# Filling block-diagonal attention operands by DMA copies instead of quadrant-wise VectorE and ScalarE instructions

## The edit

The operand's free axis goes from (token, column) to (group of four tokens, column, token in group), so that a run of 128 values, 256 bytes, is contiguous on both sides. q and v are kept in a matching order. ScalarE makes one 128x1024 high half and VectorE one low half, in plain tiles, and SyncE copies each into the diagonal blocks with four DMA copies, 16 per tile. Stationary operands are then read with a step of four values. The row store and the table loads keep to the same queue, in a new order.

```diff
-        diag = diag_words.bitcast(F16).rearrange("p (s t m) -> p s t m", s=2, m=P)
+        diag = diag_words.bitcast(F16).rearrange("p (s b m i) -> p s b m i", s=2, m=P, i=TI)
+        q_lo, v_lo = (x.bitcast(F16)[:, 0:D] for x in (qT, kvT))
 ...
+            def place(part, src, done):
+                for r in range(G):
+                    q = slice(32 * r, 32 * r + 32)
+                    sp.dma_start(diag[q, part, :, q, :], src[q, :].rearrange("p (b e) -> p b e", b=TB))\
+                        .then_inc(S[done], 16)
+            def place_q(count, freed=None):
+                sp.wait_ge(S["q_hi"], count)
+                if freed is not None:
+                    sp.wait_ge(S["ctx_ps"], freed)
+                place(0, d_hi, "dqh_in")
+                sp.wait_ge(S["q_lo"], count)
+                place(1, q_lo, "dql_in")
+            def place_v(count):
+                sp.wait_ge(S["v_hi"], count)
+                place(0, d_hi, "dvh_in")
+                sp.wait_ge(S["v_lo"], count)
+                place(1, v_lo, "dvl_in")
 ...
             def step(i, s, last):
                 j = 3 * i + s
+                now, then, rows = held(j + 1), held(j + 2), held(2 * j)
+                sp.wait_ge(S["scores"], now)
+                place_v(now)
+                if not (isinstance(j, int) and j == 0):
+                    sp.wait_ge(S["fev"], rows)
+                    sp.dma_start(out[bass.ds(P * (j - 1), P), :], h_buf[(s + 2) % 3]).then_inc(S["row_out"], 16)
+                if not (last and s == 2):
+                    place_q(then, now)
                 if s != 1 and not last:
                     q = 2 * i + (2 if s == 0 else 3)
                     sp.wait_ge(S["sv_done"], q)
                     load_tok(q)
-                if not (isinstance(j, int) and j == 0):
-                    sp.wait_ge(S["fev"], 2 * j)
-                    sp.dma_start(out[bass.ds(P * (j - 1), P), :], h_buf[(s + 2) % 3]).then_inc(S["row_out"], 16)
 ...
-            def diag_lo(src, hi_sem, lo_sem, n, quadrants=range(G)):
-                for r in quadrants:
-                    q = slice(32 * r, 32 * r + 32)
-                    dve.wait_ge(S[hi_sem], G * n + r + 1)
-                    ins = v.tensor_tensor(diag[q, 1, :, q], src[q, :].rearrange("p (t b) -> p t b", b=32),
-                                          diag[q, 0, :, q], ALU.subtract)
-                if r == G - 1:
-                    ins.then_inc(S[lo_sem], 1)
+            def low_q(n):
+                dve.wait_ge(S["q_hi"], n + 1)
+                v.tensor_tensor(q_lo, qT, d_hi[:, :], ALU.subtract).then_inc(S["q_lo"], 1)
+            def low_v(n):
+                dve.wait_ge(S["v_hi"], n + 1)
+                v.tensor_tensor(v_lo, kvT, d_hi[:, :], ALU.subtract).then_inc(S["v_lo"], 1)
 ...
+            def high_q(n):
+                act.wait_ge(S["biased"], 3 * n + 1)
+                if not (isinstance(n, int) and n == 0):
+                    act.wait_ge(S["dvh_in"], 16 * G * n)
+                a.activation(d_hi[:, :], qT, ACT.Copy).then_inc(S["q_hi"], 1)
+            def high_v(n):
+                act.wait_ge(S["biased"], 3 * n + 3)
+                act.wait_ge(S["dqh_in"], 16 * G * (n + 1))
+                a.activation(d_hi[:, :], kvT, ACT.Copy).then_inc(S["v_hi"], 1)
 ...
-                pe.wait_ge(S["dq_lo"], j + 1)
+                pe.wait_ge(S["dqh_in"], 16 * G * (j + 1))
+                pe.wait_ge(S["dql_in"], 16 * G * (j + 1))
 ...
-                        ins = t.matmul(ps_s[:, 32 * tt:32 * tt + 32], diag[:, x, tt, :], kT2[:, y, 32 * tt:32 * tt + 32],
+                        ins = t.matmul(ps_s[:, 32 * tt:32 * tt + 32], diag[:, x, tt // TI, :, tt % TI], kT2[:, y, 32 * tt:32 * tt + 32],
 ...
-                pe.wait_ge(S["dv_lo"], j + 1)
+                pe.wait_ge(S["dvh_in"], 16 * G * (j + 1))
+                pe.wait_ge(S["dvl_in"], 16 * G * (j + 1))
```

More of the change, by code:

```diff
@@ L41 @@
 SHIFT = 2
+TI = 4
+TB = TQ // TI
 NTILE = 3 * NIT
@@ L76, in build_kernel @@
         biasT = sb("biasT", [P, 3, 32], F32)
+        bias_rep = sb("bias_rep", [P, 2, 32, TI], F32)
+        d_hi = sb("d_hi", [P, D], F16)
         idx_all = sb("idx_all", [P, NIT], U32)
         idx_now = sb("idx_now", [P, 1], U32)
-        ssq = sb("ssq", [P, 4, KC], F32)
-        root = sb("root", [P, 4, KC], F32)
         amax = sb("amax", [P, 6], F32)
@@ L94, in build_kernel @@
         smax = sb("smax", [P, 32], F32)
-        ssum = sb("ssum", [P, 32], F32)
-        srec = sb("srec", [P, 32], F32)
-        moe = sb("moe", [P, 96], F32)
+        ssum = smax
+        srec = ssum
+        moe = sb("moe", [P, 58], F32)
         midx = sb("midx", [P, 8], U32)
         hsf = sb("hsf", [P, NL], F32)
+        ssq, root = (hsf[:, 32 * i:32 * i + 32].rearrange("p (n k) -> p n k", n=4) for i in range(2))
         hs2 = sb("hs2", [P, 2, NL], F16)
@@ L172, in build_kernel @@
         sv_done tokgen_ps h_tok stat1 rstd1 xn1 x1t_ps x1_hi x1_lo
-        proj evac biased k_hi k_lo dq_hi dq_lo dv_hi dv_lo
+        proj evac biased k_hi k_lo q_hi q_lo v_hi v_lo dqh_in dql_in dvh_in dvl_in
         scores smax_d ssub sexp ssum_d srec_d pnorm pT_d p_hi p_lo
@@ L205, in load_tok, with held @@
                 sp.dma_start(c_in, craw[bass.ds(q, 1), :, :].rearrange("a p e -> p (a e)")).then_inc(S["c_in"], 16)
+            def place(part, src, done):
[15 more added lines that the diff above has]
+                place(1, v_lo, "dvl_in")
+            def held(x):
+                return x if isinstance(x, int) else sp.snap(x)
             load_tok(0)
@@ L210, in _ @@
             load_tok(1)
+            sp.wait_ge(S["diag0"], 1)
+            place_q(1)
             def step(i, s, last):
                 j = 3 * i + s
+                now, then, rows = held(j + 1), held(j + 2), held(2 * j)
[6 more added lines that the diff above has]
+                    place_q(then, now)
                 if s != 1 and not last:
@@ L496, in evac @@
             def evac(n, u):
-                dst = (qT, kvT, kvT)[u // 2].rearrange("p (t b) -> p b t", b=32)[:, 16 * (u % 2):16 * (u % 2) + 16, :]
+                w, heads = u // 2, slice(16 * (u % 2), 16 * (u % 2) + 16)
                 dve.wait_ge(S["proj"], 6 * n + u + 1)
-                v.transpose(dst, pj[u % 2][:, :].rearrange("p (b t) -> p b t", t=32)).then_inc(S["evac"], 1)
+                if w == 1:
+                    dst = kvT.rearrange("p (t b) -> p b t", b=32)[:, heads, :]
+                    src = pj[u % 2][:, :].rearrange("p (b t) -> p b t", t=32)
+                else:
+                    dst = (qT, None, kvT)[w].rearrange("p (c b i) -> p b c i", b=32, i=TI)[:, heads, :, :]
+                    src = pj[u % 2][:, :].rearrange("p (b c i) -> p b c i", c=TB, i=TI)
@@ L502, in add_bias @@
+                v.transpose(dst, src).then_inc(S["evac"], 1)
             def add_bias(n, w):
-                t3 = (qT, kvT, kvT)[w].rearrange("p (t b) -> p t b", b=32)
                 dve.wait_ge(S["evac"], 6 * n + 2 * w + 2)
-                v.scalar_tensor_tensor(t3, t3, QKV_DOWN, biasT[:, w, :][:, None, :].broadcast_to([P, 32, 32]),
-                                       ALU.mult, ALU.add).then_inc(S["biased"], 1)
-            def diag_lo(src, hi_sem, lo_sem, n, quadrants=range(G)):
-                for r in quadrants:
-                    q = slice(32 * r, 32 * r + 32)
-                    dve.wait_ge(S[hi_sem], G * n + r + 1)
-                    ins = v.tensor_tensor(diag[q, 1, :, q], src[q, :].rearrange("p (t b) -> p t b", b=32),
-                                          diag[q, 0, :, q], ALU.subtract)
-                if r == G - 1:
-                    ins.then_inc(S[lo_sem], 1)
+                if w == 1:
+                    t3 = kvT.rearrange("p (t b) -> p t b", b=32)
+                    b3 = biasT[:, w, :][:, None, :].broadcast_to([P, 32, 32])
+                else:
+                    t3 = (qT, None, kvT)[w].rearrange("p (c e) -> p c e", c=TB)
+                    b3 = bias_rep[:, w // 2, :, :].rearrange("p b i -> p (b i)")[:, None, :].broadcast_to([P, TB, 32 * TI])
@@ L517, in first_norm @@
+                v.scalar_tensor_tensor(t3, t3, QKV_DOWN, b3, ALU.mult, ALU.add).then_inc(S["biased"], 1)
+            def low_q(n):
[4 more added lines that the diff above has]
+                v.tensor_tensor(v_lo, kvT, d_hi[:, :], ALU.subtract).then_inc(S["v_lo"], 1)
             def first_norm(n, slot, kind, q):
@@ L563, in scale_weight @@
                 scale_of(n)
-                if n < 3:
+                if n == 1:
                     ins = v.tensor_scalar(biasT[:, n, :], biasT[:, n, :], up[:, n:n + 1], X_SCALE * QKV_DOWN,
                                           ALU.mult, ALU.mult)
+                elif n < 3:
+                    ins = v.tensor_scalar(bias_rep[:, n // 2, :, :], biasT[:, n, :][:, :, None].broadcast_to([P, 32, TI]),
+                                          up[:, n:n + 1], X_SCALE * QKV_DOWN, ALU.mult, ALU.mult)
                 else:
@@ L605, in _ @@
```

(25 more changed lines are left out.)

## What the kernel has to compute

```python
h = _L0_tok_ref(A_abslog, A_phase, x, 1024)            # 2 * Re(einsum('chn,hnl->chl', C, exp(dtA * t)))
h = concatenate([h, _L0_txt_ref(x_txt, orig_table, new_table)], axis=1)
# attention, on the layer-normed h: q, k, v = (hn @ w.T + b).reshape(B, S, 32, 32)
scores = einsum("bshd,bstd->bsht", q, k) / sqrt(32)
probs = softmax(scores, axis=-1)
h = h + einsum("bsht,bstd->bshd", probs, v).reshape(B, S, E)
# ffn, on the layer-normed h: base matrix plus top-2 of 8 LoRA experts of rank 8
h = h + (xf @ W_base.T + _moe_lora(xf, gate_W, A, B))
```

## Baseline

| what | value |
|---|---|
| profiled execution's span | 2823.4 us |
| median of three runs | 2818.72 us |
| TensorE matmuls busy | 2538.1 us (90%) |
| VectorE busy | 2233.1 us (79%) |
| ScalarE busy | 798.2 us (28%) |
| GpSimd busy | 612.6 us (22%) |
| DMA, hardware queue | 18432 packets, 51.89 MB, 4.9% of 16 engines |
| chain that ended last | VectorE 42%, TensorE 36%, issue 14%, ScalarE 7% |

### Profiler output for the unedited kernel

One profiled execution on the slowest core, in us unless ns is written; L12 is line 12 of the kernel. 1 busy time (PEld: TensorE's weight loads), 2 busy tenths in 40 slices (PEclk: granted clock), 3 DMA queues, 4 the chain that ended last, 5 costly groups with the idle time before them and its releaser, 6 DMA issues.

```text
span 2823.4 us, 50067 instructions
## 1 busy us (share of the span) xinstructions
PE 2538.1 (90%) x21104; PEld 1333.3 (47%) x21104; DVE 2233.1 (79%) x2820; ACT 798.2 (28%) x903; POOL 612.6 (22%) x485
## 2 busy tenths in 40 slices
PE   1469999999999999999999999999999999999995
PEld 0135545445544545454454545554454554445553
DVE  6878888787878878787887778878777887878775
ACT  4632323222222222232323222222223232222321
POOL 3331312222122222212222131222213122221200
PEclk9789999999999999999999999999999999999997
DMA  4200000000000000000000000000000000000000
GB/s 200 99 4 19 19 19 11 19 19 9 19 19 19 11 9 26 12 19 19 19 11 9 26 11 19 11 19 19 9 27 11 19 11 19 19 9 19 16 9 16
DMA packets 20933, 63.42 MB, mean 22 GB/s; under 512 B 2817, under 2 KB 11137, under 8 KB 19585
## 3 DMA queue, kind: packets, MB, share of 16 engines
q1 hardware_dynamic: 18432, 51.89, 4.9%
q0 software_dynamic: 2304, 8.39, 0.9%
HBM read 32.75 MB, written 27.53 MB: 21 GB/s over the span
## 4 chain that ended last, share of the span: by engine, by line
DVE 42%; PE 36%; issue 14%; ACT 7%; POOL 1%; DVEq 0%; DMA 0%; POOLq 0%; ACTq 0%
PE pj L881 23%; DVE area L512 17%; DVE area L500 5%; PE ps_s L924 4%; PE ps_c L941 4%; DVE area L493 2%; DVE area L662 2%; DVE area L649 2%; DVE smax L647 2%; DVE ssum L651 2%; ACT area L824 2%; PE ps_t L875 2%; ACT area L784 2%; ACT area L831 2%; PE pj L980 1%
## 5 line engine op out<-in xcount | busy, mean ns | idle before, releaser
L881 PE MATMUL pj<-area 128*128 128x512 f16 x9216 | 2051.6, 381 | 122.7 <-DVE area L500 91.7
L881 PEld LDWEIGHTS pj<-area 128*128 128x128 f16 x9216 | 886.0, 98 | 1194.4 <-DVE area L500 110.1
L512 DVE TENSOR_TENSOR area<-area 32x1024 f16<-32x1024 f32 x384 | 592.9, 1544 | 4.7
L336 POOL TENSOR_TENSOR area<-area,srec 128x1024 f32<-128x1024 f32 x48 | 135.3, 2819 | 1324.5 <-DVE srec L655 1324.5
L789 ACT ACTIVATE area<-area 32x1024 f16<-32x1024 f32 x384 | 403.1, 1050 | 7.0
L500 DVE STREAM_TRANSPOSE area<-pj 128x512 f32<-128x512 f32 x288 | 307.0, 1067 | 86.0 <-PE pj L881 83.6
L293 POOL TENSOR_SCALAR rs<-mv 128x1 f32<-128x1 f32 x96 | 53.5, 557 | 742.1 <-DVE mv L484 742.0
L784 ACT ACTIVATE area<-ps_t 128x1024 f16<-128x1024 f32 x96 | 98.2, 1023 | 348.4 <-PE ps_t L875 347.3
L834 ACT ACTIVATE area<-area 128x1024 f16<-128x1024 f32 x47 | 49.7, 1057 | 499.3 <-DVE area L505 499.3
L505 DVE SCALAR_TENSOR_TENSOR area<-area,biasT 128x1024 f32<-128x1024 f32 x144 | 177.1, 1230 | 5.2
L924 PE MATMUL ps_s<-area 128*128 128x32 f16 x4608 | 124.0, 178 | 37.7 <-issue 37.7
(11 more groups left out here) (147 smaller groups left out, 1795.4 us busy)
## 6 DMA issues: line engine op xcount, KB each, us to landing
out_rows<-area SPq DMA_DIRECT2D x48, 512.0 KB, 2.7
area<-in_wq SPq DMA_DIRECT2D x2, 2048.0 KB, 12.6
area<-in_wk SPq DMA_DIRECT2D x2, 2048.0 KB, 21.9
area<-in_wv SPq DMA_DIRECT2D x2, 2048.0 KB, 30.9
area<-in_craw SPq DMA_DIRECT2D x32, 128.0 KB, 2.1
area<-in_wb SPq DMA_DIRECT2D x2, 2048.0 KB, 10.2
power_tables<-area SPq DMA_DIRECT2D x1, 2304.0 KB, 6.9
area<-power_tables SPq DMA_DIRECT2D x32, 72.0 KB, 2.0
```

The lines of the kernel that those rows point to most:

```text
L336: g.tensor_tensor(out=p3, in0=p3, in1=srec[:, :, None].broadcast_to([P, 32, 32]), op=ALU.mult)\
L512: ins = v.tensor_tensor(diag[q, 1, :, q], src[q, :].rearrange("p (t b) -> p t b", b=32), diag[q, 0, :, q], ALU.subtract)
L881: ins = t.matmul(dst, xT[:, x, k, :], w[:, k, y, HALF * half:HALF * (half + 1)], start=(k == 0 and a == 0), stop=(stop and k == KC - 1 and ...
```

## Measured

Slower: a run takes 12.3% more time than it did.

The changed kernel takes 3168.87 us, the median of four runs (3166.72 to 3170.59), against 2819.74 us for the kernel before (four runs timed with it): a ratio of 1.123, with a 95% interval of 1.1214 to 1.1246. The profiled execution's span is 3168.0 us.

What follows compares the result with a forecast made beforehand. The prediction took a nearly always busy TensorE, with the VectorE chain feeding it, to set the time, and SyncE's queue order to decide the change: 2819 - 70 + 396 + 25 = 3170 us, range 2960 to 3400.

Steps and rivals of the forecast that it cites:

- the place of two loads in SyncE's order: On SyncE's queue: power-table and coefficient loads now stand behind q copies awaiting context matmuls, delaying GpSimd's token generation and both rstd pairs.
- How far the load lands after context: Load landing after the context matmuls end, behind eight 64 KB copies in many pieces: estimated 8 us, between 4 and 14.
- The stall: TensorE waiting for rstd after context: 19.2 instead of 6.0 us, 13 us of stall in each of 30 tiles, 396 us.
- The clock: TensorE's clock, lower after such stalls, may add some 25 us.
- the VectorE relief: VectorE gains 8.8 us per tile from fewer subtractions, estimated to buy only 1.5 us per tile, some 70 us in 48 tiles.

## Afterwards

### Why the prediction was right, and where its terms were off

The forecast was 3170 us (2960 to 3400), slower with a chance of 0.92; 3168.87 us was measured. The mechanism was right. That the figure is met to about 1 us is luck: three terms were off, and their errors nearly cancelled.

**The main cause: the place of two loads in SyncE's order.** The forecast said that the table and coefficient loads, issued behind eight DMA copies that wait for the context matmuls, would hold GpSimd at token generation, and with it the rstd that TensorE's transposes need. This is what happened, and it is the whole loss: with the loads alone put back at the head of the step, and every copy kept, the kernel took 2766.16 us instead of 3168.87, 402.7 us less, and was 1.8% faster than the kernel before the change. TensorE's idle time ahead of the transposes was 384.5 us in the changed kernel and 62.9 us with the loads put back.

**How far the load lands after context: right, though for another reason.** The estimate was 8 us, from the number of small pieces to be moved. Measured in one tile: 2022.11 to 2030.25, 8.1 us. But it is not the moving of the pieces: each copy lands in 2.1 us, while SyncE spends 0.65 us from one issue to the next, 5.2 us for eight, then 0.9 us up to the coefficient load's own issue and 2.06 us for its landing. Whether the pieces make the issue longer (0.61 us for a copy of 64 KB, 0.37 us for the store of 512 KB) no run varied. With the loads moved ahead of seven of the eight issues, the load started 4.6 us sooner and the kernel took 3065.96 us. The Trainium skill ("DMA: Bandwidth & Descriptors", section "Issuing engines are not separate DMA queues") says that the sequencer time to initiate a DMA is usually small relative to the DMA itself. For these copies the trace doesn't agree: 0.65 us of issue stands beside 2.1 us to landing, and eight issues cost more than one landing.

**The stall: too large, 396 us forecast, 322 us measured.** The term that was off took GpSimd's 9.7 us of generation over from the trace before. In the stall it took 6.86 us. VectorE then stands still too: of the 9.70 us before, VectorE was busy for 8.49; of the 6.86 us after, for 0.00. Three of the six instructions make up the whole difference: before, beside VectorE subtractions with two operands in SBUF, they took 2.02, 2.13 and 2.04 us, and in the stall 1.04, 1.26 and 1.05. The second instruction, which before ran beside a VectorE transpose out of PSUM, took 1.04 us in both. Three rows of VectorE and three of GpSimd before, then four of GpSimd in the stall (start, us, what):

```profile
2014.25 2.84 DVE L512 TENSOR_TENSOR area<-area 32x1024 f16<-32x1024 f32 x1
2017.10 1.08 DVE L500 STREAM_TRANSPOSE area<-pj 128x512 f32<-128x512 f32 x1
2018.21 4.08 DVE L512 TENSOR_TENSOR area<-area 32x1024 f16<-32x1024 f32 x2
2017.95 1.04 POOL L280 TENSOR_TENSOR area<-area 128x512 f32<-128x512 f32 x1
2019.07 2.13 POOL L282 TENSOR_TENSOR area<-area 128x512 f32<-128x512 f32 x1
2021.16 2.04 POOL L283 TENSOR_TENSOR area<-area 128x512 f32<-128x512 f32 x1
...
2030.38 1.04 POOL L314 TENSOR_TENSOR area<-area 128x512 f32<-128x512 f32 x1 [27.53 <-DMA area<-in_craw]
2031.38 1.04 POOL L315 TENSOR_TENSOR area<-area 128x512 f32<-128x512 f32 x1
2032.49 1.26 POOL L317 TENSOR_TENSOR area<-area 128x512 f32<-128x512 f32 x1
2033.71 1.05 POOL L318 TENSOR_TENSOR area<-area 128x512 f32<-128x512 f32 x1
```

In the run with the loads moved ahead of seven copies that second instruction ran beside such a subtraction, and took 2.02 us. The DMA engines were busy then too (a share of 0.65), but in the 9.70 us before, with the same lengthening, their share was 0.00. The Trainium skill ("SBUF — State Buffer", section "SBUF: two separate sides") says that such a VectorE instruction and a GpSimd instruction that reads SBUF exclude each other on a shared port pair. These durations agree with it; no run varied that alone.

**The clock: right in direction, too small, 25 us forecast.** In the 2 us after a stall TensorE's granted clock is 0.50, that is 1.2 of 2.4 GHz, and eight transposes take 1.94 us; in a tile with no stall ahead it is 1.00 and they take 1.10 us. The two stretches of the changed kernel (stretch; its length; busy time of TensorE, its weight loads, VectorE, ScalarE and GpSimd; granted clock; DMA share; GB/s):

```profile
2040.10:2042.10 2.00, 1.98 (x9) 1.84 (x10) 0.50 (x1) 0.00 (x1) 0.00 (x0) 0.50 0.00 0
...
2165.90:2167.10 1.20, 1.18 (x10) 1.05 (x11) 0.59 (x1) 0.05 (x1) 0.00 (x0) 1.00 0.00 0
```

With the loads put back, the transposes, the projections and the matmuls that make the token rows were 83.9 us shorter in sum (26.3, 45.0 and 12.6). That this is all clock is an inference from such stretches. The shorter stall, 321.6 us, and this together are 405.5 us, close to the 402.7 measured.

**What the VectorE relief bought: 70 us forecast, 51.5 us measured, and one cost left out.** With the loads put back the kernel is 51.5 us faster than before (2817.63 to 2766.16), though VectorE's busy time fell by 515.1 us (2233.1 to 1718.0). The forecast left out that the stationary operand is now read with a step of four values. That lengthened the scores and context matmuls from 124.0 and 122.8 us to 160.4 and 160.6; with consecutive reads, which take other elements of the operand, they returned to 124.0 and 122.8 us and the kernel took 2733.54 us. So the rest of the change, VectorE's relief in the main, is worth 84.1 us without the step, and the step takes 32.6 us of it back; no run divides the 84.1 us further. The total came out right because a stall term 74 us too large stood against a clock term 59 us too small and a gain 19 us too large: -51 + 322 + 84 in place of -70 + 396 + 25.

**The copies' own traffic was not the cause.** Packets on the hardware queue went from 18432 to 227328 and their share of the 16 engines from 4.9% to 14.4%, yet no wait of the scores or context matmuls for a copy shows among TensorE's idle times, and all copies are present in the kernel of 2766.16 us.

### What to carry to other kernels

When work moves to a DMA queue, write down the queue's new order and, for each transfer that now stands later, who waits for it and what that engine does next in its own order; here two loads that were not even changed cost 402.7 us by standing behind a wait for the same tile's context and the issue of eight copies. Count a copy's issue time on its sequencer as well as its landing. And a layout that makes a copy contiguous may make a matmul's operand strided: look at both sides before counting the gain.

### What the runs showed of the hardware that was not expected

- A step of four f16 values (8 bytes) in the stationary operand costs time: 4608 matmuls of 32 columns took 124.0 us with consecutive reads and 160.4 us with the step, 26.9 against 34.8 ns each, at a mean granted clock of 0.976 in both runs. Their weight loads went from 122.7 to 159.8 us. The Trainium skill ("SBUF — State Buffer", section "Door 1: The DMA port swizzle") says that consecutive accesses to the same 16-byte line hit full bandwidth, so that a step of up to 8 bf16 values would be free. For the stationary operand here the measurement differs, and it decides.
- VectorE's transposes of q and v out of PSUM became shorter with the new destination order: in one tile of the changed kernel those of q and v take 0.71 to 0.72 us, and the two of k, whose order was kept, 1.06 and 1.14 us. The mean of all 288 fell from 1067 to 850 ns. It is 850 ns too with the loads put back, where GpSimd generates beside VectorE again, so less work on GpSimd is not the reason. Two of q, then two of k, in the changed kernel:

```profile
2003.41 0.72 DVE L541 STREAM_TRANSPOSE area<-pj 128x512 f32<-128x512 f32 x1 [2.55 <-PE pj L930]
...
2008.59 0.72 DVE L541 STREAM_TRANSPOSE area<-pj 128x512 f32<-128x512 f32 x1 [0.99 <-PE pj L930]
...
2013.77 1.06 DVE L541 STREAM_TRANSPOSE area<-pj 128x512 f32<-128x512 f32 x1 [1.65 <-PE pj L930]
2018.95 1.14 DVE L541 STREAM_TRANSPOSE area<-pj 128x512 f32<-128x512 f32 x1 [4.12 <-PE pj L930]
```
